# Graph attention, layer 1: one triangle of the symmetric exponentials is computed and kept, the other is read back by transposing DMA

## What was changed

The exponentials of layer 1 form a symmetric matrix. The 16 x 16 blocks of 512 x 512 are now split: where the neighbours' block is the row block or a later one (136 blocks, 272 groups, "direct") the scores and exponentials are computed; where it is an earlier one (120 blocks, 240 groups, "mirrored") they are read back. In a direct group ScalarE takes the exponential twice, once in float32 and once rounded to bfloat16 (the high part); VectorE subtracts to get the low part, and both are kept in one buffer of a ring of eight, `whole`. The groups off the diagonal are stored from there to a DRAM scratch, 512 KB each, by DMAs issued on ScalarE. A mirrored group is filled by one transposing DMA of 512 KB, issued on SyncE, from rows of 2048 bytes of which it reads 1024. VectorE then multiplies both parts by the mask in one instruction with all operands in two bytes. The mask is therefore expanded to words of two bytes, 16 instructions for 8 groups in place of 8. The weighted sum has the operands exchanged: `mov` is stationary and the weights move, six matmuls of 512 columns for a group, and the sum stands transposed in PSUM, so that ScalarE copies it out and TensorE turns it back at the end of each block. The order of the chunks in a block is set by `chunk_order`. The loops are unrolled. The normed rows are brought into `xnt` by 16 transposing DMAs in place of TensorE; the column sums are taken during block 0. The steps of layer 0 that norm a block get one more short instruction, and the last feature column is kept as a column of ones, with the others relative to it.

```diff
 GJ = 2
-NG = JT // GJ
 GW = GJ * BLK
+GB = BLK // (GJ * P)
+NG = NB * GB
 CJ = 16
 NC = JT // CJ
-CG = CJ // GJ
+CB = CJ * P // BLK
...
-MR = 4
+ER = 8
+WR = 3
 AHEAD = 4
-E0 = 12
+E0 = 13
...
+    xn_blocks = xs_dram.bitcast(F16).rearrange("(b r) d -> b r d", b=NB)[:, :, 4 * D:6 * D]
+    es_dram = nc.dram_tensor("exps_scratch", (NB * (NB - 1) // 2, BLK, 2 * BLK), BF16, kind="Internal").ap()
...
+    def norm_d():
+        dve.wait_ge(s_rn, b + 1)
+        nc.vector.scalar_tensor_tensor(out=n2[:, :], in0=rnorm[:, :], scalar=XS, in1=rstd[:, :],
+                                       op0=ALU.mult, op1=ALU.mult).then_inc(s_step, 1)
+
     def normed_rows():
-        dve.wait_ge(s_rn, b + 1)
+        dve.wait_ge(s_step, base + 10)
         for i in range(TB):
-            ins = nc.vector.tensor_scalar(y[:, i, :], x1[:, i, :], rnorm[:, i:i + 1], XS,
-                                          ALU.mult, ALU.mult)
+            ins = nc.vector.tensor_scalar(y[:, i, :], y[:, i, :], mv[:, i, 0:1], n2[:, i:i + 1],
+                                          ALU.subtract, ALU.mult)
         ins.then_inc(s_step, 1)
 
     def x1_low():
         dve.wait_ge(s_hi, b * 2 + 1)
-        nc.vector.tensor_tensor(x1_out[:, :, 3 * D:4 * D], x1, x1_out[:, :, 2 * D:3 * D],
+        nc.vector.tensor_tensor(x1_out[:, :, 3 * D:4 * D - 1], x1[:, :, 0:D - 1], x1_out[:, :, 2 * D:3 * D - 1],
                                 ALU.subtract).then_inc(s_step, 1)
...
+def chunk_order(b):
+
+    mixed = b // CB
+    direct, mirrored = list(range(mixed + 1, NC)), list(range(mixed))
+    turns = {0: [mixed] + direct, 1: direct[:1] + mirrored + direct[1:] + [mixed],
+             2: direct + mirrored[:1] + [mixed] + mirrored[1:], 3: [mixed] + mirrored}
+    return turns[mixed]
+
+
+def groups_of(b):
+
+    return [(b, at, half) for c in chunk_order(b) for at in range(c * CB, (c + 1) * CB) for half in range(GB)]
+
+
+GROUPS = [group for b in range(NB) for group in groups_of(b)]
+PLACE = {group: n for n, group in enumerate(GROUPS)}
+
+
+def is_direct(n):
+
+    return GROUPS[n][1] >= GROUPS[n][0]
+
+
+def is_stored(n):
+
+    return GROUPS[n][1] > GROUPS[n][0]
+
+
+DIRECT = [n for n in range(len(GROUPS)) if is_direct(n)]
+TURN = {n: k for k, n in enumerate(DIRECT)}
...
+def pair_of(low, high):
+
+    return low * (2 * NB - low - 1) // 2 + high - low - 1
...
-        mov_flat = sb("mov1", [P, JT * M1], F16)
+        mov = sb("mov1", [P, JT, 2, D], F16)
         xnt = sb("xnt", [P, 2, N], F16)
-        mask = sb("mask1", [P, CJ * BLK // 2], U16)
+        mask = sb("mask1", [P, CJ * BLK], U16)
         exps = sb("exps", [P, 2, GW], F32)
-        wts = sb("wts", [P, MR * GW], F32)
-        low = sb("low", [P, MR, GJ, BLK], BF16)
-        tiny32 = sb("tiny32b", [1, M1N], F32)
-        tiny_hi = sb("tiny_hi1", [1, M1N], BF16)
-        tiny_lo = sb("tiny_lo1", [1, M1N], BF16)
-        part = sb("part1", [P, TB, XA], F32)
-        sums = sb("sums1", [P, TB, XA], F32)
+        whole = sb("whole", [P, ER, 2 * GW], BF16)
+        wts = sb("wts", [P, WR, 2, GW], BF16)
...
+        def split(n):
+
+            return whole[:, n % ER, :].rearrange("p (a h r) -> p a h r", a=GJ * GB, h=2)
+
+        def wait_slot(eng, n):
+
+            if n >= ER:
+                eng.wait_ge(s_wts, n - ER + 1)
+                if is_stored(n - ER):
+                    eng.wait_ge(s_kept[n % ER], 16 * stores_up_to(n - ER))
...
+            def turn_block(k):
+
+                sp.dma_start_transpose(xnt[:, :, k * BLK:(k + 1) * BLK], xn_blocks[k]).then_inc(s_xn[k], 16)
+
+            def load_mov(k):
+
+                sp.dma_start(mov_rows[:, k * TL:(k + 1) * TL, :],
                              xs_rows[:, k * TL:(k + 1) * TL, D:2 * D]).then_inc(s_mov[k], 16)
-                if k == LS:
-                    store_x1(nc, sp, f, xs_rows, NB - 1)
+
+            def load_mirrored(n):
+
+                b, at, half = GROUPS[n]
+                wait_slot(sp, n)
+                for part in range(GB):
+                    source = PLACE[(at, b, part)]
+                    sp.wait_ge(s_kept[source % ER], 16 * stores_up_to(source))
+                sp.dma_start_transpose(whole[:, n % ER, :].rearrange("p (t r) -> p t r", r=BLK),
+                                       es_dram[pair_of(at, b), :, half * BLK:(half + 1) * BLK])\
+                    .then_inc(s_load[n % ER], 16)
...
+            def add_up():
+
+                for j in range(JT):
+                    for half in range(2):
+                        mm = nc.tensor.matmul(totals[:, 0:1], mov[:, j, half, :], ones[:, :],
+                                              start=(j == 0 and half == 0), stop=(j == JT - 1 and half == 1),
+                                              skip_group_check=True)
+                mm.then_inc(s_cs, 1)
+
+            def make_scores(n):
+
+                b, at, half = GROUPS[n]
+                k = TURN[n]
+                if b == 0:
+                    pe.wait_ge(s_xn[at], 16)
+                wait(pe, s_exps, k - 1)
+                for j in range(GJ):
+                    jt = (at * GB + half) * GJ + j
+                    for m, (left, right) in enumerate(((0, 0), (0, 1), (1, 0))):
+                        mm = nc.tensor.matmul(scores[:, k % 2, j, :], xnt[:, left, jt * P:(jt + 1) * P],
+                                              xnt[:, right, b * BLK:(b + 1) * BLK], start=(m == 0), stop=(m == 2))
+                mm.then_inc(s_scores, 1)
+
+            def weigh(n):
+                b, at, half = GROUPS[n]
+                q = n % NG
+                if b == 0:
+                    pe.wait_ge(s_mov[at * CB // TL], 16)
+                pe.wait_ge(s_wts, n + 1)
+                for j in range(GJ):
+                    jt = (at * GB + half) * GJ + j
+                    first, last = q == 0 and j == 0, q == NG - 1 and j == GJ - 1
+                    for m, (left, right) in enumerate(((0, 0), (1, 0), (0, 1))):
+                        mm = nc.tensor.matmul(acc[:, b % 2, :], mov[:, jt, left, :],
+                                              wts[:, n % WR, right, j * BLK:(j + 1) * BLK],
+                                              start=(first and m == 0), stop=(last and m == 2), skip_group_check=True)
+                mm.then_inc(s_used, 1)
+
+            def turn_back(b):
+
+                pe.wait_ge(s_out, b + 1)
+                wait(pe, s_step, (b - 1) * E1 + 2)
+                for i in range(TB):
+                    mm = nc.tensor.transpose(back[:, i, :], turned[:, i * P:(i + 1) * P], ident[:, :])
+                mm.then_inc(s_back, 1)
...
-            for k in range(JT // TT):
-                load = k // 2
-                if k % 2 == 0:
-                    pe.wait_ge(s_xn[load % LS], (load // LS + 1) * 16)
-
-                wait(pe, s_thi, k - 1)
-                wait(pe, s_tlo, k - 1)
-                for half in range(2):
-                    for i in range(TT):
-                        mm = nc.tensor.matmul(scores[:, k % 2, half, i * P:(i + 1) * P],
-                                              xn_in[:, load % LS * TL + k % 2 * TT + i, half * D:(half + 1) * D],
-                                              ident16[:, :],
-                                              start=True, stop=True, skip_group_check=True)
-                mm.then_inc(s_turn, 1)
-                if k % 2 == 1:
-                    pe.wait_ge(s_mov[load], 16)
-                    for j in range(load * TL, (load + 1) * TL):
-                        mm = nc.tensor.matmul(acc[0:1, 0, 0:M1N], ones16[:, 0:1], mov[:, j, ONE:M1],
-                                              start=(j == 0), stop=(j == JT - 1), skip_group_check=True)
-            mm.then_inc(s_cs, 1)
-            pe.wait_ge(s_thi, JT // TT)
-            pe.wait_ge(s_tlo, JT // TT)
-
-            def make_scores(b, g, slot, n):
-
-                wait(pe, s_exps, n - 1)
-                for j in range(GJ):
-                    for m, (left, right) in enumerate(((0, 0), (0, 1), (1, 0))):
-                        mm = nc.tensor.matmul(scores[:, slot, j, :],
-                                              xnt[:, left, ds((g * GJ + j) * P, P)],
-                                              xnt[:, right, ds(b * BLK, BLK)],
-                                              start=(m == 0), stop=(m == 2))
-                mm.then_inc(s_scores, 1)
-
-            def weigh(b, g, q, first=False, end=False):
-                pe.wait_ge(s_low, b * NG + g + 1)
-                for i in range(TB):
-                    if first:
-
-                        pe.wait_ge(s_open, b * TB + i + 1)
-                        for n, row in enumerate((tiny_hi, tiny_lo)):
-                            nc.tensor.matmul(acc[:, i, 0:M1N], ones16[0:1, :], row[:, :],
-                                             start=(n == 0), stop=False, skip_group_check=True)
-                    for j in range(GJ):
-                        at = 2 * (((q % MR) * GJ + j) * BLK + i * P)
```

(272 more changed lines are left out.)

103 lines of the change are left out of this document (25 added, 78 removed).

## The computation

```python
x = _layernorm(x + L0(x, inlayer2, adj, W1, w2, b2, w3, b3))   # layer 0: masked softmax of f1[i] + f2[j], times x
# layer 1
norm2 = jnp.linalg.norm(x, axis=1, keepdims=True)
cos = beta[0] * (x @ x.T) / (norm2 @ norm2.T + 1e-07)
masked = cos + (1.0 - adj) * -1000000000.0
x = _layernorm(x + jax.nn.softmax(masked, axis=1) @ x)
```

## The kernel as it stood

| | |
|---|---|
| median of 3 runs | 2564.27 us (2564.01 to 2565.22) |
| the profiled execution | 2561.77 us, span 2560.0 us |
| busy in the span | PE 2463.4 us (96%), DVE 2343.2 (92%), ACT 1439.1 (56%), POOL 145.7 (6%) |
| DMA over the span | 320.42 MB, mean 125 GB/s |

### Its profile

How to read it: one execution, slowest core, us unless ns; L and a number is a source line. 1 busy time by engine, 2 the same in 40 slices (tenths; PEclk the granted TensorE clock), 3 DMA queues, 4 the chain that set the end, 5 groups by cost and what they waited for, 6 DMA issues and landing times.

```text
span 2560.0 us, 54636 instructions
## 1 busy us (share of the span) xinstructions
PE 2463.4 (96%) x20063; PEld 1534.9 (60%) x20190; DVE 2343.2 (92%) x4181; ACT 1439.1 (56%) x1953; POOL 145.7 (6%) x69
## 2 busy tenths in 40 slices
PE   6699999999999999979999999999999999999998
PEld 6555555555555555546666666666666666666665
DVE  6889999998998999968999999999999999999998
ACT  2677777777777777744444444444444444444444
POOL 1000000000000000000000000000000000000000
PEclk9999999999999999999999999999999999999999
DMA  7588888888888888850000000000000000000000
GB/s 241 182 272 286 287 288 287 286 284 285 285 287 286 287 288 285 281 159 22 5 4 8 8 4 4 8 4 8 4 8 4 8 4 8 4 4 8 8 4 9
DMA packets 192130, 320.42 MB, mean 125 GB/s; under 512 B 6374, under 2 KB 55846, under 8 KB 192038
## 3 DMA queue, kind: packets, MB, share of 16 engines
q1 hardware_dynamic: 188710, 306.44, 35.8%
q0 software_dynamic: 3328, 12.58, 1.5%
HBM read 302.19 MB, written 16.81 MB: 125 GB/s over the span
## 4 chain that ended last, share of the span: by engine, by line
issue 56%; DVE 0%; POOL 0%; ACT 0%; POOLq 0%; ACTq 0%
POOL rstd L1119 0%; ACT result L1097 0%; POOLq L1117 0%; DVE y L581 0%; POOL rstd L644 0%; DVE stats L545 0%; ACTq L885 0%; DVE mv L553 0%; DVE inv L574 0%; DVE ident L1123 0%; DVE ve L558 0%; DVE shift L1208 0%; DVE y L579 0%; POOL rnorm L646 0%; DVE ones L1124 0%
## 5 line engine op out<-in xcount | busy, mean ns | idle before, releaser
L1077 ACT ACTIVATE exps<-scores,beta_shift,beta_scale 128x1024 f32<-128x1024 f32 x512 | 615.8, 1205 | 706.7 <-PE scores L1014 629.3
L786 ACT ACTIVATE upper<-f_row,f2big 128x512 bf16<-128x512 f32 x1024 | 655.1, 710 | 281.2 <-PE acc L748 277.4
L1031 PE MATMUL acc<-mov,wts 128*128 128x257 f16 (+1 forms) x4096 | 749.6, 275 | 5.9 <-DVE low L1175 4.5
L1014 PE MATMUL scores<-xnt 128*128 (+1 forms) x3072 | 746.7, 379 | 0.0
L1033 PE MATMUL acc<-mov,low 128*128 128x129 f16 (+1 forms) x4096 | 719.5, 222 | 0.0
L1167 DVE TENSOR_TENSOR wts<-exps,mask 128x1024 f32<-128x1024 f32 x512 | 619.1, 1220 | 41.6 <-ACT exps L1077 36.1
L1175 DVE TENSOR_TENSOR low<-wts 128x1024 bf16<-128x1024 f32 x512 | 618.4, 1218 | 0.0
L748 PE MATMUL acc<-upper,xw 128*128 128x512 bf16 x1922 | 582.6, 379 | 33.6 <-DVE lower L842 25.5
L748 PE MATMUL acc<-lower,xw 128*128 128x512 bf16 x2047 | 609.9, 379 | 0.1
L1031 PEld LDWEIGHTS acc<-mov,wts 128*128 128x128 bf16 x4096 | 404.7, 99 | 131.7 <-issue 33.2
L1033 PEld LDWEIGHTS acc<-mov,low 128*128 128x128 bf16 x4096 | 405.2, 99 | 54.6
(11 more groups left out here) (121 smaller groups left out, 751.3 us busy)
## 6 DMA issues: line engine op xcount, KB each, us to landing
stage<-in_adj SPq DMA_DIRECT2D x256, 1024.0 KB, 5.4
x_scratch<-x_flat SPq DMA_DIRECT2D x16, 768.0 KB, 6.6
space<-in_L_gnn_inlayer POOLq DMA_DIRECT2D x8, 1024.0 KB, 11.0
f_row<-f_scratch SPq DMA_DIRECT2D x16, 256.0 KB, 5.3
x_blk<-in_x SPq DMA_DIRECT2D x16, 256.0 KB, 5.4
wts<-x_scratch SPq DMA_DIRECT2D x8, 512.0 KB, 6.7
mov<-x_scratch SPq DMA_DIRECT2D x8, 512.0 KB, 7.1
x_blk<-x_scratch SPq DMA_DIRECT2D x16, 256.0 KB, 2.8
```

The lines of the kernel that those rows point to most:

```text
L786: ins = nc.scalar.activation(upper[:, g % UR, j * BLK:(j + 1) * BLK], f1_row[:, par, :], ACT.Relu, bias=f2big[:, jt:jt + 1], scale=BIG)
L1014: mm = nc.tensor.matmul(scores[:, slot, j, :], xnt[:, left, ds((g * GJ + j) * P, P)], xnt[:, right, ds(b * BLK, BLK)], start=(m == 0), sto ...
L1031: nc.tensor.matmul(acc[:, i, 0:M1N], wts_hi[:, at + 1:at + 2 * P:2], mov[:, g * GJ + j, ONE:M1], start=False, stop=False, skip_group_check ...
L1077: nc.scalar.activation(exps[:, g % 2, :], scores[:, g % 2, :, :].rearrange("p j i -> p (j i)"), ACT.Exp, bias=beta_shift[:, 0:1], scale=be ...
```

## Forecast, written ahead of the run

The prediction took VectorE to become layer 1's bound in place of TensorE: 2564 - 185 (blocks) - 30 (start) = about 2350 us, plus 25 for loads in the last blocks, so 2375 us, range 2315 to 2640.

## Measured

Run time went down by 3.3%.

The changed kernel takes 2478.04 us (median of 4 runs, 2466.01 to 2490.59), the kernel before 2564.74 us measured beside it: a ratio of 0.9665, 95% interval 0.9641 to 0.9689, so 3.4% faster. The forecast was 2375 us.

A forecast was written before the change was run, and what follows sets the result against it.

The forecast's parts named there:

- VectorE becomes the bound, with 1157 us of work in the 16 blocks: Layer 1's blocks: VectorE sets the time, 2.70 us a direct group, 1.56 a mirrored one, plus block ends, 1157 us.
- 4% of gaps, 48 us: Layer 1's blocks: gaps of 4% on top of VectorE's 1157 us of work, giving 1205 us against 1390 before.
- 25 us for the loads: Last blocks of layer 1, nearly all mirrored: a load's 1.83 us exceeds VectorE's 1.56 a group, so 25 us added.
- Transposing loads at twice a plain load's time, 3.67 us, as the way to slower, 2595 us: Layer 1's mirrored groups: at 3.67 us a load, DMA binds from 7 mirrored blocks on; chance of slower overall 0.27.
- 30 us from the start of layer 1: Preparation filling 1125 to 1200 us shrinks by about 30 us, as block 0 can start on its first columns.
- 2.71 us for a group before: TensorE in layer 1 before the change: 22 matmuls a group, 10205 matmuls in 1245 us, given as 2.71 us a group.

## Afterwards

### Why the forecast had the side right and the gain twice too large

The change makes the kernel 87 us faster because 240 of 512 groups are no longer computed: with all groups computed and the rest of the change kept, the kernel took 2686 us, against 2478 us with mirroring and 2564 us before. The mirroring brings 208 us. The rest of the change gives back 122: a block of 32 direct groups takes 95 to 96 us where a block took 86.6, in the traces 141 us more in all 16, and the shorter start and tail of layer 1 return 16. Six of a direct block's 9 us are the mask, which costs VectorE twice as much: with half of its expansion left out, the blocks with 28 to 32 direct groups took 86 to 88 us. The forecast had a gain of 189 us (2564 to 2375). It missed because two terms were too small: the time that VectorE waits in direct groups, and the waits for the transposing loads.

Point by point:

- **VectorE becomes the bound, with 1157 us of work in the 16 blocks.** The work was right: 1158 us busy. That it is the bound all through was wrong. Taking half of the mask's expansion away, about 101 us of VectorE's work in the blocks, gained 49 us; the last block did not get shorter (74.6 us against 71.5). Leaving the block ends out, 30 us of work, gained nothing.
- **4% of gaps, 48 us.** This is the first term that was mis-sized: beside its waits for the loads VectorE stood idle for 89 us, 74 of them for ScalarE and 9 for TensorE. The 4% was read from the kernel before, where TensorE was busy 1380 of 1386 us and VectorE followed. After the change the two are close in a direct group: TensorE takes 2.59 us and VectorE 2.28, and VectorE's mask comes on top as one piece of 3.33 us for 8 groups. Behind that piece TensorE waits about 2 us. After it TensorE is the slower one, and VectorE, whose input comes from TensorE by way of ScalarE, waits 0.2 to 0.4 us at a group. Averages over a chunk (the 8 groups of one mask expansion) hide this: in a block of direct groups VectorE has 2.80 us of work a group with mask and block ends, and TensorE 2.59, but 2.98 was measured with all groups direct.

  Two rivals for these waits fell. The half clock is not needed for them: they were 94 us in the kernel with plain loads and half of the mask, whose blocks had no half clock at all, and 75 us where spare matmuls had cut the half clock from 82 to 25 us. The block ends are not their source: they were 96 us with the ends left out. That TensorE loses its time behind the mask's piece is shown by an edit: with half of the mask's expansion left out, its four waits at the starts of block 2's chunks fell from 9.2 to 2.7 us together, and the block from 92.1 to 85.7 us. That VectorE's tenths of a us at the other groups come from the near-equal rates is read from the timeline. A deeper buffer, a mask spread over the groups, a ring of `wts` with four buffers (the change cut it to three) and one exponential for a direct group in place of two were not tried.
- **25 us for the loads.** The second term: VectorE waited 76.8 us for them. The forecast priced a transposing load like a plain one, 512 KB in 1.83 us, and the 25 us had no sum behind them: with every load and store at 1.83 us the DMA of any block is 30 x 1.83 = 55 us, no more than VectorE's work in the last block. In the last block the transposing loads come every 2.38 us (9 in 21.44), where a mirrored group asks VectorE for about 1.6 us. With plain loads of the same bytes the kernel took 2418 us, 60 us less, and the waits were gone; 19 us of them came back as waits for ScalarE. The 1.83 us, read from layer 0, is not a plain load's limit either: with plain loads and half of the mask together, nine loads in a row landed 1.36 us apart, at 381 GB/s, where the last block ran at 224 GB/s with transposing ones. The Trainium skill, page "DMA: Bandwidth & Descriptors", section "Latency and other measured facts", has 261 GB/s for a transposing DMA that is not contiguous in its middle dimension; the trace gives less, and it decides. Its page "Advanced Engine Details and Errata", section "X-Bar Transpose (TRN2)", has transposing DMAs as fast as regular ones; for loads of this shape these runs contradict it.
- **Transposing loads at twice a plain load's time, 3.67 us, as the way to slower, 2595 us.** The mechanism named was the right one. The loads took 2.38 us, 1.3 times the 1.83 us from which the forecast started.
- **30 us from the start of layer 1.** It was 19.5, with 1.7 at the tail: a miss of 9 us.
- **2.71 us for a group before.** The quotient that the forecast names, 22 matmuls a group and 10205 in 1245 us, gives 2.68; it gives 2.71 once the 8 short matmuls that open each block are taken off, and 86.6 us a block bears that out. This is no part of the miss.
- **The half clock, not in the forecast.** TensorE idled more and stood at 1.2 GHz for 82 us of the blocks (none before). With its idle time at the chunks' start filled with spare matmuls it stood there for 25 us, and the kernel took 2474 us, 4 us less, which is not clear of noise; the waits for the loads and for ScalarE stayed as they were. So it explains little of the 103 us. What a us of it costs stays open: block 0, the same work in five of the kernels, took 90.8 to 95.5 us with 0 to 10.2 us at half clock, which is 0.46 us for each us, and this price is too high for the 4 us gained.

So the miss of 103 us is, in the trace, 52 us more waiting for loads (76.8 against 25), 41 us more of other gaps (89 against 48) and 9 us of start and tail. That the limits take turns, one hiding what is saved at the other, is shown by the two edits together: plain loads alone gained 60 us, the halved mask alone 49, both 173.5. The sign came out as forecast for the reason that was given, fewer groups to compute.

Left open is what sets a transposing load's 2.38 us. The ring of buffers does not: in the last block a buffer was free at least 5 us before its load was issued. SyncE's queue was held 2.1 us by each (a plain load holds it 0.36), and a load landed 4.6 us after its start, so only about two were under way at once. But the DMA engines were busy all the time as well: their share was 1.15 in that block at 224 GB/s, and 1.09 with plain loads at 381 GB/s. Either can be the limit.

Also open is why leaving out the block ends gained nothing at all. Its trace shows the 30 us of work returned as 44 us of waits (22 us for ScalarE, 16 for the loads, 6 for TensorE) and 51 us more at half clock. At block 0's 0.46 us for each us that would be 24 us, an estimate; which came first was not told apart.

### What to carry to other kernels

When a change brings two engines close to each other, do not put the sum at the larger average with the old gaps: lay out one period with its lumps (here 3.33 us of mask in a chunk) against the depth of the buffers, and price each kind of period by itself. Price a DMA of a kind that the trace does not hold with a spread, and look at the stretch where it is densest: here the first blocks, with few loads, had room for it and the last had not. A rate read where something else set the pace, like layer 0's 286 GB/s, is not the DMA's limit. Before working on one limit, take the neighbouring one away in a trial, since a saving that is hidden there (49 us alone, 114 us once the loads were plain) decides which comes first.

### What the runs showed of the hardware

- A transposing DMA of 512 KB from rows of 1024 bytes at a pitch of 2048 came every 2.38 us on SyncE's queue (9 in 21.44 us); a plain one of the same bytes held the queue 0.36 us, and nine landed 1.36 us apart.
- With the 240 transposing loads the page counts 526,182 packets under 512 bytes, with plain ones 30,822. The Trainium skill, page "DMA: Bandwidth & Descriptors", section "SDMA does more than copy", gives the crossbar's transpose a tile of 256 bytes. The trace agrees: 240 loads of 512 KB in pieces of 256 bytes are 491,520, and the counts differ by 495,360.
- TensorE stood at 1.2 GHz for 82 us of the blocks where it waited 1.9 to 3.2 us at the start of most chunks; with 1.7 us of each such wait filled it stood there for 25 us. With plain loads and half of the mask, where it waited at most 1.9 us at the start of a chunk, it stood at 2.4 GHz in all blocks. With all groups computed it waited 1.9 to 2.4 us at nearly every chunk's start and stood at 1.2 GHz for 55 of 1526 us.
